# Graph attention and four transformer layers on one core: first stage rebuilt, scores and contexts regrouped

**Trace summary.** How to read it: one execution, slowest core, us unless ns; L and a number is a source line. 1 busy time by engine, 2 the same in 40 slices (tenths; PEclk the granted TensorE clock), 3 DMA queues, 4 the chain that set the end, 5 groups by cost and what they waited for, 6 DMA issues and landing times.

```text
span 678.9 us, 11318 instructions
## 1 busy us (share of the span) xinstructions
PE 666.8 (98%) x4330; PEld 613.1 (90%) x4330; DVE 496.4 (73%) x1192; ACT 390.0 (57%) x709; POOL 16.8 (2%) x32
## 2 busy tenths in 40 slices
PE   8999999999999999999999999999999999999996
PEld 5899999999999999888888988889998889888996
DVE  5998859586777877879763786648697647876385
ACT  3434655637474747256574765657585747656471
POOL 1000000000000000020000000000000000000000
PEclk9999999999999999999999999999999999999999
DMA  8735354363726333356431245204573311552001
GB/s 328 274 137 186 140 186 176 149 245 117 278 86 250 140 117 139 140 185 228 156 124 70 79 151 210 88 1 140 209 251 140 139 70 47 184 185 95 18 1 47
DMA packets 15411, 100.31 MB, mean 148 GB/s; under 512 B 2518, under 2 KB 3203, under 8 KB 6275
## 3 DMA queue, kind: packets, MB, share of 16 engines
q1 hardware_dynamic: 12320, 89.18, 36.3%
q0 software_dynamic: 1936, 9.86, 3.8%
q10 hardware_dynamic: 1106, 0.61, 0.4%
HBM read 98.83 MB, written 0.81 MB: 147 GB/s over the span
## 4 chain that ended last, share of the span: by engine, by line
PE 81%; DVE 8%; ACT 6%; issue 3%; DMA 1%; POOL 0%; ACTq 0%; POOLq 0%; DVEq 0%
PE bank L1332 16%; PE bank L1334 15%; PE bank L1333 15%; PE bank L1456 4%; PE bank L1351 4%; PE bank L1597 4%; PE bank L1623 4%; PE bank L1356 4%; PE bank L1353 4%; PE bank L1610 3%; ACT w_hi L420 2%; PE bank L1498 2%; DVE w_lo L755 2%; PE bank L1390 1%; DMA idx_i<-in_dst 1%
## 5 line engine op out<-in xcount | busy, mean ns | idle before, releaser
L755 DVE TENSOR_TENSOR w_lo<-raw,w_hi 128x2304 fp32r<-128x2304 f32 (+3 forms) x61 | 146.9, 2411 | 19.8 <-ACT w_hi L420 17.9
L420 ACT ACTIVATE w_hi<-raw 128x2304 fp32r<-128x2304 f32 (+3 forms) x77 | 154.8, 2031 | 7.4 <-PE bank L1356 7.4
L1332 PE MATMUL bank<-w_hi,act_hi 128*128 128x384 f32 x306 | 106.2, 347 | 1.6 <-DVE w_lo L916 1.2
L1334 PE MATMUL bank<-w_hi,act_lo 128*128 128x384 f32 x306 | 102.5, 335 | 0.0
L1333 PE MATMUL bank<-w_lo,act_hi 128*128 128x384 f32 x306 | 102.4, 335 | 0.0
L1332 PE MATMUL bank<-act_hi,w_hi 128*128 128x256 f32 x336 | 99.0, 295 | 0.0
L1333 PE MATMUL bank<-act_lo,w_hi 128*128 128x256 f32 x336 | 94.9, 282 | 0.0
L1334 PE MATMUL bank<-act_hi,w_lo 128*128 128x256 f32 x336 | 94.8, 282 | 0.0
L1332 PEld LDWEIGHTS bank<-act_hi,w_hi 128*128 128x128 f32 x336 | 64.0, 191 | 7.1 <-issue 5.7
L624 ACT ACTIVATE prob<-prob,nmax 128x256 f32<-128x256 f32 x96 | 47.7, 498 | 39.4 <-DVE nmax L1087 39.2
L1333 PEld LDWEIGHTS bank<-act_lo,w_hi 128*128 128x128 f32 x336 | 64.2, 191 | 0.0
(11 more groups left out here) (207 smaller groups left out, 1208.4 us busy)
## 6 DMA issues: line engine op xcount, KB each, us to landing
raw<-in_slabs SPq DMA_DIRECT2D x71, 1152.0 KB, 5.2
av<-in_avec POOLq DMA_DIRECT2D x8, 768.0 KB, 4.5
bias<-dist_dram POOLq DMA_DIRECT2D x1, 2304.0 KB, 9.8
raw<-in_slabs SPq DMA_DIRECT2D x2, 672.0 KB, 4.0
raw<-in_slabs SPq DMA_DIRECT2D x2, 576.0 KB, 8.1
res<-in_x SPq DMA_DIRECT2D x2, 384.0 KB, 3.7
av<-in_a POOLq DMA_DIRECT2D x1, 768.0 KB, 4.5
out<-v_nat SPq DMA_DIRECT2D x4, 192.0 KB, 1.9
```

The lines of the kernel that those rows point to most:

```text
L420: nc.scalar.activation(w_hi[0:rows, r, 0:n], raw[0:rows, r, 0:n], ACT.Copy)\
L755: nc.vector.tensor_tensor(w_lo[0:rows, r, 0:n], raw[0:rows, r, 0:n], w_hi[0:rows, r, 0:n].bitcast(F32), ALU.subtract)\
L1332: nc.tensor.matmul(to, a_hi, b_hi, start=start, stop=False)
L1334: return nc.tensor.matmul(to, a_lo, b_hi, start=False, stop=stop)
```

**Starting point.**

- median of 3 runs: 680.36 us (677.95 to 680.58)
- profiled execution: 680.72 us, span 678.9 us
- TensorE busy: 666.8 us, 98%
- VectorE busy: 496.4 us, 73%
- ScalarE busy: 390.0 us, 57%
- TensorE's share of the chain that ended last: 81%
- moved by DMA: 100.31 MB, mean 148 GB/s

**Reference program.**

```python
x = x + gnn(layernorm(x))        # two graph attention layers, 8 heads of 768, then 1 head
x = x + ffn(layernorm(x)[None])  # four layers, 12 heads of 64, sequence 256

# gat_layer: h = x @ W; e = leaky_relu(alpha_s[src] + alpha_d[dst]); softmax over the edges
# of one dst; out = segment_sum(h[src] * alpha, dst)
# ffn, layer i:
nx = t5_layer_norm(h, ln1[i])
q, k, v = nx @ attn_q[i], nx @ attn_k[i], nx @ attn_v[i]
attn = softmax(einsum(q, k) + bias)
h = h + einsum(attn, v) @ attn_o[i]
nx = t5_layer_norm(h, ln2[i])
y = relu(nx @ ffn_wi[i]) @ ffn_wo[i]
if i in (1, 3):
    y = y + moe_ffn(nx, gate_w, moe_w1, moe_w2)   # 8 experts, top 2
h = h + y
```

**Patch.** In the first stage GpSimd makes the iota (before: a row loaded by DMA and spread by a matmul with ones), so that the index loads are first in their queue; token block 0 is normalised by ScalarE and block 1 by VectorE, each with its own reciprocal root; the slabs after the first are issued one by one as earlier loads land; the counting matmuls lie elsewhere among the projections; the zero matmuls that opened and closed accumulations are replaced by start and stop flags, and the loop over heads is unrolled on TensorE. In the layers the pairs of scores, turns and contexts are put in another order, two pairs together in places, with four turned buffers where there were two and two banks more for scores.

```diff
--- before.py
+++ after.py
@@ -60,7 +60,8 @@
 
 FEATURE_BANK = (0, 1, 2, 7, 0, 1, 1, 7, 0, 1, 7, 0)
 VALUE_BANK = (7, 0, 1, 7)
-SCORE_BANK, TURN_BANK, CTX_BANK = 2, 4, 6
+SCORE_BANK = (2, 4, 2, 2, 4, 2)
+TURN_BANK, CTX_BANK = 4, 6
 PB = 4
...
@@ -328,7 +328,8 @@
             sp.dma_start(ident[:, :], ident_in).then_inc(ident_loaded, 16)
             sp.dma_start(raw[:, 0, 0:SLAB // 2], slabs[0, :, 0:SLAB // 2]).then_inc(first_loaded, 16)
             sp.dma_start(raw[:, 0, SLAB // 2:], slabs[0, :, SLAB // 2:]).then_inc(raw_loaded[0], 16)
-            for r in range(1, RING):
+            for r, (landed, value) in enumerate(((x1_loaded, 16), (first_loaded, 16), (raw_loaded[0], 16)), 1):
+                sp.wait_ge(landed, value)
                 sp.dma_start(raw[:, r, :], slabs[r]).then_inc(raw_loaded[r], 16)
             with sp.Fori(1, GH) as k:
...
             nc.gpsimd.memset(zeros[:, :], 0.0).then_inc(pool_const, 1)
-            nc.gpsimd.memset(ones_row, 1.0).then_inc(pool_const, 1)
+            nc.gpsimd.iota(iota_b[:, :, :], [[1, N], [0, 2]], base=0, channel_multiplier=0,
+                           allow_small_or_imprecise_dtypes=True).then_inc(iota_ready, 1)
             nc.gpsimd.memset(minus_half[:, :], -0.5).then_inc(pool_const, 1)
-            pool.wait_ge(pool_const, 3)
...
+                nc.gpsimd.tensor_tensor(rs_out[:, 1:2], rs_in[:, 1:2], minus_half[:, 1:2], ALU.pow)\
+                    .then_inc(rstd_ready, 1)
+
+            first_power(1)
+            pool.wait_ge(rstd0_ready, 1)
+            nc.gpsimd.tensor_tensor(shift[:, :], minus_mean[:, :], rs_out[:, 0:1], ALU.mult).then_inc(shift_ready, 1)
+            second_power(1)
             head_vectors(0, avec[0])
             pool.wait_ge(dist_ready, 1)
             pool.dma_start(dist_dram, dist[:, :]).then_inc(dist_stored, 16)
@@ -380,12 +397,8 @@
...
-            nc.scalar.activation(iota_b[:, :, :], bank[6][:, 0:N].unsqueeze(2).to_broadcast([P, N, 2]), ACT.Copy)\
-                .then_inc(iota_ready, 1)
-            act_high(0, 0)
+            act.wait_ge(shift_ready, 1)
+            for half in range(2):
+                nc.scalar.activation(h_nat[:, 0, 0, cols(half)], res[:, 0, cols(half)], ACT.Identity,
+                                     scale=rs_out[:, 0:1], bias=shift[:, :]).then_inc(nx0_ready, 1)
             act.wait_ge(first_loaded, 16)
             nc.scalar.activation(w_hi[:, 0, 0:SLAB // 2], raw[:, 0, 0:SLAB // 2], ACT.Copy).then_inc(first_hi_ready, 1)
-            act_high(0, 1)
+            act_high(0, 0)
             act.wait_ge(raw_loaded[0], 16)
             nc.scalar.activation(w_hi[:, 0, SLAB // 2:], raw[:, 0, SLAB // 2:], ACT.Copy).then_inc(hi_ready, 1)
+            act_high(0, 1)
             split(0, 1, first=True)
             h_copy(0, 0, 0, 0, 4)
...
                     scores_exp(ly, 2)
-                    context_high(ly, 0)
-                    probT_copy(ly, 1)
-                    split_pos(it, p0 + 6)
-                    context_high(ly, 1)
+                    context_high(ly, 0, 2)
+                    split_pos(it, p0 + 7)
                     probT_copy(ly, 2)
-                    split_pos(it, p0 + 7)
-                    context_high(ly, 2)
+                    context_high(ly, 2, 1)
                     scores_exp(ly, 3)
+                    scores_exp(ly, 4)
...
-                own.link(ins)
-                nc.vector.tensor_scalar(rs_in[:, :], mv[:, :, 1], 1e-5, None, ALU.add).then_inc(rs_ready, 1)
-                if between is not None:
-                    between()
-                dve.wait_ge(rstd_ready, n)
-                for g in range(4):
-                    half, b = divmod(g, 2)
-                    nc.vector.tensor_scalar(to[:, b, cols(half)], t[:, b, cols(half)], mv[:, b, 0:1],
-                                            rs_out[:, b:b + 1], ALU.subtract, ALU.mult).then_inc(done, 1)
...
-            layernorm(res, h_nat[:, 0], 1, nx_ready, index_pairs)
-            one_hots(1)
-            act_low(0, 0)
+            for b in range(NB):
+                dve.wait_ge(x1_loaded if b else x_loaded, 16)
+                for half in range(2):
+                    ins = nc.vector.bn_stats(stats[:, b, half, :], res[:, b, cols(half)])
+                own.link(ins)
+                own.link(nc.vector.bn_aggr(mv[:, b, :], stats[:, b, 0:2, :]))
+                if b == 0:
+                    nc.vector.tensor_scalar(minus_mean[:, :], mv[:, 0, 0:1], -1.0, None, ALU.mult)
+                nc.vector.tensor_scalar(rs_in[:, b:b + 1], mv[:, b, 1:2], 1e-5, None, ALU.add)\
+                    .then_inc(rs_ready if b else var0_ready, 1)
+            dve.wait_ge(idx_loaded, 32)
+            own.link(nc.vector.tensor_copy(idx_b[:, :, :], idx_i[:, :, :].rearrange("p e c -> p c e")))
+            dve.wait_ge(iota_ready, 1)
+            one_hots(0)
+            dve.wait_ge(rstd_ready, 1)
+            for half in range(2):
+                nc.vector.tensor_scalar(h_nat[:, 0, 1, cols(half)], res[:, 1, cols(half)], mv[:, 1, 0:1],
+                                        rs_out[:, 1:2], ALU.subtract, ALU.mult).then_inc(nx_ready, 1)
             dve.wait_ge(first_hi_ready, 1)
             nc.vector.tensor_tensor(w_lo[:, 0, 0:SLAB // 2], raw[:, 0, 0:SLAB // 2],
                                     w_hi[:, 0, 0:SLAB // 2].bitcast(F32), ALU.subtract).then_inc(first_lo_ready, 1)
-            act_low(0, 1)
+            act_low(0, 0)
             dve.wait_ge(hi_ready, 1)
             nc.vector.tensor_tensor(w_lo[:, 0, SLAB // 2:], raw[:, 0, SLAB // 2:],
                                     w_hi[:, 0, SLAB // 2:].bitcast(F32), ALU.subtract).then_inc(lo_ready[0], 1)
-            for n in range(2, 5):
+            act_low(0, 1)
+            for n in range(1, 3):
                 one_hots(n)
             split(1, 1)
-            for n in range(5, 8):
+            for n in range(3, 7):
                 one_hots(n)
             split(2, 2)
-            for n in range(8, 11):
+            for n in range(7, 11):
                 one_hots(n)
             alphas(0, 0, 0)
             one_hots(11)
@@ -1060,7 +1056,7 @@
             for g in range(4):
                 half, tok = divmod(g, 2)
...
             pe.wait_ge(pool_const, 1)
-            for b in range(NB):
-                nc.tensor.matmul(bank[2 + b][:, 0:N], zeros[:, 0:P], zeros[:, 0:N], start=True, stop=False)
-            for n in range(40):
-                if n == 16:
-                    pe.wait_ge(pool_const, 2)
-                    pe.wait_ge(iota_loaded, 16)
-                    nc.tensor.matmul(bank[6][:, 0:N], ones_row, iota[:, :], start=True, stop=True)\
-                        .then_inc(iota_full, 1)
+            for n in range(44):
                 nc.tensor.matmul(bank[1][:, 0:N], zeros[:, 0:P], zeros[:, 0:N], start=True, stop=True)
...
+            for half in range(2):
+                pe.wait_ge(nx0_ready, half + 1)
+                pe.wait_ge(nx_ready, half + 1)
+                turn_half(0, half, h_nat[:, 0])
             count_edges(0, 1)
-            for half in range(2):
-                pe.wait_ge(nx_ready, 2 * half + 2)
-                turn_half(0, half, h_nat[:, 0])
-            count_edges(1, 2)
             pe.wait_ge(first_lo_ready, 1)
             by_tokens(0, 0, act_hi, act_lo, bank[4][:, 0:HALF], chunks=range(3),
                       ready=lambda c: pe.wait_ge(act_lo_ready, c + 1))
+            pe.wait_ge(rel_loaded, 2 * 16)
+            nc.tensor.matmul(bank[0][0:H, 0:REL], rel_sb[:, :], buckets[:, :], start=True, stop=True)\
+                .then_inc(dist_full, 1)
             pe.wait_ge(lo_ready[0], 1)
             by_tokens(0, 0, act_hi, act_lo, bank[4][:, 0:HALF], chunks=range(3, KC),
                       ready=lambda c: pe.wait_ge(act_lo_ready, c + 1)).then_inc(h_part, 1)
-            pe.wait_ge(rel_loaded, 2 * 16)
-            nc.tensor.matmul(bank[0][0:H, 0:REL], rel_sb[:, :], buckets[:, :], start=True, stop=True)\
-                .then_inc(dist_full, 1)
-            count_edges(2, 4)
             features(0, 1, 0, groups=(1,))
-            count_edges(4, 6)
+            count_edges(1, 3)
             features(0, 1, 0, groups=(2,))
-            count_edges(6, 8)
+            count_edges(3, 6)
             features(0, 1, 0, groups=(3,))
-            count_edges(8, 10)
+            count_edges(6, 9)
             features(1, 1, 2, groups=(0,))
-            count_edges(10, 13)
+            count_edges(9, 12)
             features(1, 1, 2, groups=(1,))
             source_row(0)
-            count_edges(13, EC // 4)
-            for b in range(NB):
-                last = nc.tensor.matmul(bank[2 + b][:, 0:N], zeros[:, 0:P], zeros[:, 0:N], start=False, stop=True)
-            last.then_inc(count_full, 1)
+            count_edges(12, EC // 4)
             features(1, 1, 2, groups=(2, 3))
             turn_weights(0)
 
             pe.wait_ge(dist_ready, 1)
             pe.wait_ge(count_ready, 2)
-            for b in range(4):
```

(137 more changed lines are left out.)

66 lines of the change are left out of this document (26 added, 40 removed).

**Forecast.** The prediction took TensorE as the bound, busy 666.8 of 678.9 us. It summed 3 + 1 + 3 + 0.5 = 7.5 us, took 6.5 off 680.4 us, and forecast 673.9 us, range 668.5 to 679.0.

**After the run.** New time over old: 0.9894, so faster.

The changed kernel takes 672.41 us (671.99 to 672.67, 4 runs) beside 679.92 us for the kernel before (677.95 to 680.58, 4 runs): a ratio of 0.9894, 95% interval 0.9872 to 0.9916, 7.5 us or 1.1% less. Its profiled execution took 672.67 us with a span of 671.0 us.

A forecast was written before the change was run, and what follows sets the result against it.

The forecast's parts named there:

- the two places of the gain: Where TensorE waits or issues slower than it could: the first 20 us, and seams between short and wide matmuls.
- two terms of 1.5 us together: Eight zero matmuls dropped on the way, about 1 us; the unrolled head loop, perhaps 0.5 us.
- The prediction's term for a seam: Layers: 0.1 us each way, 5 fewer stretches, 0.5 to 1 us a layer, 2 to 4 us in four.
- The prediction's danger: Layers: longer chains make turns or contexts arrive before inputs; 2 us lost per layer, about 682 us; slower 0.07.
- 3 us forecast: First stage: second half of the feature projection about 3 us earlier, most of it staying since TensorE is full afterwards.
- The mechanism that the prediction named: First stage: ScalarE normalises one block early, VectorE does two pieces instead of four, 0.8 us less.
- such a loss: First stage: VectorE, full until 30 us, must deliver postponed one-hots, losing some early time; 6.5 of 7.5 us taken.

The follow-up runs named there:

- new stage, slabs at once: The changed kernel with all four slab loads issued at once, as before the change: 672.37 us (671.97 to 673.26, 4 runs).

**Why the prediction was right, and where its sum was off.**

The forecast was 673.9 us, faster, and the kernel takes 672.41 us instead of 679.92 us. Direction, size and the two places of the gain were right; the shares were not. That the sum came so near is in part luck: the layers brought 2.3 us more than forecast, two terms of 1.5 us together brought nothing, and some 2 us of the first stage's gain depend on which of two ways the old first stage took in the executions it is compared with.

**The main cause is the order of TensorE's short matmuls in the layers.** The kernel before with the layers' edits alone took 672.91 us beside 680.19 us, with 5.33 us of it between the turns at both ends of the four layers; the changed kernel gains 5.35 us there. (The other 2 us of that difference lie in the first stage, though the edit does not touch it; see below.) What is saved is seams, the changes between the wide matmuls of the projections and the short ones of the attention. Putting two score pieces of each layer back between wide matmuls, with the same buffers and the same work, cost 3.4 us (675.79 us): 0.42 us for each piece.

**The prediction's term for a seam was mis-sized.** It took 0.1 us for the way back to wide matmuls and as much for the way in, for 13 stretches of short matmuls a layer against 8, turns counted as well, and came to 2 to 4 us in four layers, 3 in the sum. The way back was read rightly (0.28 us from start to start instead of 0.17) and the way in guessed rightly (0.10 us), but the loss inside the stretch was missed: eight scores alone take 1.06 us, sixteen in a row 1.93 us, 0.19 us for each stretch. Together that is 0.41 us, twice the 0.2 us allowed. And turns were counted as if they cost the same. They cost nothing. In the changed kernel a stretch of eight turns between wide matmuls starts 0.12 us after the last wide one, as another wide one would; the turns and the first wide matmul after them take 0.99 us from start to start, and at the paces inside such stretches (0.109 us a turn, 0.12 us a wide matmul) they would take 0.99 us:

```profile
317.62 0.28 PE L1329 MATMUL bank<-act_hi,w_lo 128*128 128x256 f32 x1
317.74 1.04 PE L1589 MATMUL bank<-ident,prob 128*128 128x128 f32 x8
318.53 0.36 PE L1327 MATMUL bank<-act_hi,w_hi 128*128 128x256 f32 x1
318.73 0.28 PE L1328 MATMUL bank<-act_lo,w_hi 128*128 128x256 f32 x1
```

Wide matmuls and turns are shown as 128*128, scores as 64*128 and contexts as 128*64: the loss comes with a change of that shape. In the order of the two programs, scores and contexts stand in 12 stretches a layer before and in 5 after, three of which hold both kinds: 24 changes of shape before, 13 after. Added up from start to start over a layer of each trace, the stretches of scores and contexts with the matmuls at their edges cost 1.8 us less, 0.17 us for each of the 11 changes saved; the two score pieces put back are four changes a layer and cost 0.21 us each. The Trainium skill, "TensorEngine Tiling (Array Packing)", section "Key Properties", says that a change of tiling mode drains TensorE; the traces agree in kind, and give the price of leaving the full shape for eight scores and coming back as 0.42 us. That the drain is the whole of it was not tried.

**Part of the layers' gain was given back by a new wait.** The prediction's danger, longer chains that leave TensorE waiting for inputs, is there in small: two pairs of turns now stand next to each other, and the second must wait until ScalarE has copied the first pair out of its bank. In the first layer, of the kernel before and then of the changed kernel:

```profile
344.57 1.04 PE L1610 MATMUL bank<-ident,prob 128*128 128x128 f32 x8
345.53 1.13 PE L1597 MATMUL bank<-kT,qT 64*128 64x256 f32 x8
...
349.83 1.04 PE L1610 MATMUL bank<-ident,prob 128*128 128x128 f32 x8
350.80 1.09 PE L1623 MATMUL bank<-probT,v_nat 128*64 128x256 f32 x8
```

```profile
343.67 1.04 PE L1589 MATMUL bank<-ident,prob 128*128 128x128 f32 x8
345.08 1.11 PE L1589 MATMUL bank<-ident,prob 128*128 128x128 f32 x8 [0.38 <-ACT probT L642]
346.13 1.13 PE L1576 MATMUL bank<-kT,qT 64*128 64x256 f32 x8
```

The list of TensorE's waits has it four times, once a layer, 1.5 us together. From start to start it costs more than the idle time shown: the sixteen turns took 0.96 and 0.97 us in two stretches and take 2.46 us in one, 0.5 us a layer. 1.8 us less 0.5 us is 1.3 us a layer, which is what the landmarks show (1.32 to 1.36 us).

**The first stage: 3 us forecast, 2.65 us in the two profiles, 0.9 us beside most executions of the kernel before.** The mechanism that the prediction named, a block normalised earlier and by two engines, is there: the last piece of normalising ends at 9.4 us instead of 12.6 us, and the first wide matmul starts at 12.25 us instead of 16.13 us. But 3.9 us at that point are 2.65 us at the first aggregation, because VectorE sets the latter. In the changed kernel its chain of one-hots, slab halves and edge weights had a hole of 1.53 us for a free one-hot buffer, and TensorE stood 0.8 us waiting for its edge weights. With one block of one-hots counted earlier by TensorE the hole was gone, the first aggregation 1.1 us earlier and the kernel 1.0 us faster (671.37 us). The prediction expected such a loss and took 1 us for it.

**What the prediction could not see in one profile is that the old first stage comes out two ways.** Its starting row, the first wide matmul at 16.13 us, was from the later one. With the first stage's part alone the kernel took 677.56 us, while 23 executions of the kernel before gave 17 between 678.1 and 679.3 us and 6 between 680.2 and 680.8 us: 0.9 us beside the first group, 2.9 us beside the second. The changed kernel beside the layers' part alone says the same, 672.41 against 672.91 us. So part of the new stage's worth is that none of the 28 executions with it was 2 us late. Loading the indices first in the old stage left both groups (4 of 12 and 8 of 12 executions), and the profiled one was of the later group with its indices early: late indices are not needed for it. In the profiled execution of the kernel before, though, they were late too, and the one-hots made from them ended within 0.2 us of the warm-ups, so in that one either would have held back the turns. What differs in all three profiles of the old stage is the pace of TensorE's warm-up matmuls, which TensorE must finish ahead of the turns: 24 of them took 4.68 us in the kernel before (0.195 us each), 4.23 us with the indices first and 2.79 us (0.116 us each) with the layers' part alone. The profile's page and its table by stages of 1 us show a granted clock of 1.00 in all three; but the first record of the granted clock at full speed lies elsewhere in each trace. In us from the span's start (old stage: the first stage of the kernel before; new stage: that of the changed kernel):

```
kernel                      full clock from   first aggregation
old stage, before           10.46             57.53
old stage, indices first     9.65             57.07
old stage, new layers        4.45             55.32
new stage, slabs at once     7.36             55.46
new stage, block earlier     5.69             53.77
new stage, changed kernel    5.53             54.88
new stage, two pieces back   5.00             54.62
new stage, old layers        4.82             54.40
```

Until that record the warm-up matmuls, which run from 1.46 us on, start 0.213 us apart (256 columns, the level of 1.2 GHz), and after it 0.109 us (that of 2.4 GHz), in all eight traces. The Trainium skill, "TensorE: Matmul & The Clock Gate", section "Part 1: The HAM clock gate (the "warmup" mystery)", says that TensorE starts at 1.2 GHz, is let up to 2.4 GHz by activity, and that the moment differs between runs of one kernel. The traces agree in kind; here the moments lie up to 6 us apart. That the late rise makes the later group is read from three profiles of the old stage, not from an experiment that moves it, and is not shown for the unprofiled executions. Why no profile of the new stage had a rise after 7.4 us is open.

**Two small terms brought nothing that shows.** The dropped zero matmuls were to bring 1 us and the unrolled head loop 0.5 us. From the first aggregation to the first layer's second turn the kernel before takes 239.35 us and the changed kernel 239.45 us, and from the second aggregation to the sixth both take 30.85 us from one to the next. The four zero matmuls ahead of the first aggregation (56.68 to 57.53 us) lay where TensorE in the changed kernel waits 0.78 us for ScalarE's copy of the edge weights: work in the shadow of a wait. From the turning of the edge weights to the aggregation the kernel before takes 1.28 us and the changed kernel, without the zeros, 1.43 us. So the sum between the two profiles is 5.35 us in the layers and 2.65 us ahead of them, less 0.1 us between, 7.9 us, where the prediction had 3 us for the layers, 3 us for the first stage, 1 us for the zero matmuls and 0.5 us for the loop, less 1 us.

**What to carry to other kernels.**

On a full TensorE count the changes of matmul shape, not only the matmuls: here eight scores (64*128) by themselves among matmuls of 128*128 cost 0.42 us more than in a row with others, and turns in the full shape nothing, so pieces of like shape belong together as far as buffers and banks allow, but not so close that the second must wait for a copy of the first. Measure time saved at an early point again at the next place where another engine sets the pace: VectorE let only 2.65 us of 3.9 us through. And where a kernel's runs fall in two groups, look at which one the profile is from before taking a row of its first microseconds as the starting point.

**What the runs showed of the hardware.**

- TensorE's granted clock rose to full level between 4.45 and 10.46 us after the start, in kernels that all issue warm-up matmuls from 1.46 us on. The share of the clock in the profile's page reads 1.00 before the rise too; the distance between starts (0.213 or 0.109 us for 256 columns) shows it there.
- GpSimd's iota of 128x512 bf16 took 2.90 us, and was ready at 4.3 us, before anything wanted it (the one-hots start at 7.36 us); in the kernel before, the row by DMA and matmul was spread by ScalarE at 6.66 us.
- Holding back the slab loads let ScalarE take the first half slab 0.6 us earlier and moved the median time not at all (672.41 and 672.37 us).
